# Two graph attention layers over 16 graphs on one core: weight preparation and the second graph's front moved, dummy matmuls added, last projection and sums split, order within joints changed

**Profile.** The page is one execution under the profiler, slowest core; times in us unless marked ns, Lnnn a source line. Parts: engine busy times, 40 slices in busy tenths (PEclk is TensorE's granted clock), DMA queues, the critical chain, the costliest instruction groups (busy, mean ns, idle before and its releaser), DMA issues.

```text
span 1232.7 us, 30486 instructions
## 1 busy us (share of the span) xinstructions
PE 1131.1 (92%) x12272; PEld 975.9 (79%) x12464; DVE 951.6 (77%) x2217; ACT 706.4 (57%) x1330; POOL 470.8 (38%) x559
## 2 busy tenths in 40 slices
PE   4668999999999999999999999999999999999876
PEld 2456879788887989888787978888797888878665
DVE  4477878796978879696887879698787969788472
ACT  3546657475575747566565756666574755756210
POOL 2333433443442444444343443434334434423200
PEclk9878999999999999999999999999999999999897
DMA  5010010111110011111001011100101110000000
GB/s 183 19 35 3 18 51 19 36 36 36 35 36 18 20 35 36 35 36 36 18 20 52 19 36 36 36 26 13 50 20 35 36 36 18 3 18 2 5 15 17
DMA packets 27962, 37.99 MB, mean 31 GB/s; under 512 B 1456, under 2 KB 18992, under 8 KB 27824
## 3 DMA queue, kind: packets, MB, share of 16 engines
q1 hardware_dynamic: 27824, 36.05, 9.1%
HBM read 27.66 MB, written 8.39 MB: 29 GB/s over the span
## 4 chain that ended last, share of the span: by engine, by line
PE 69%; DVE 14%; ACT 8%; issue 7%; POOL 1%; DMA 1%; POOLq 0%; ACTq 0%; DVEq 0%
PE b_banks L1109 13%; PE a_o L1093 13%; PE b_banks L1121 9%; PE a_o L1079 7%; PE b_banks L983 4%; PE b_banks L984 4%; PE b_banks L985 4%; DVE weights L771 4%; ACT SIGN L469 3%; PE b_banks L1130 2%; PE a_g L1054 2%; PE a_o L1002 2%; PE b_banks L1054 2%; DVE y_store L716 1%; PE b_banks L975 1%
## 5 line engine op out<-in xcount | busy, mean ns | idle before, releaser
L469 ACT ACTIVATE SIGN<-a_g,NEGR 128x512 int8<-128x512 f32 x512 | 310.0, 695 | 23.8 <-PE a_g L1054 23.8
L1109 PE MATMUL b_banks<-V,weights 128*128 128x129 f32 x2048 | 239.1, 275 | 0.8 <-DVE V L742 0.8
L1109 PEld LDWEIGHTS b_banks<-V,weights 128*128 128x128 f32 x2048 | 237.3, 192 | 3.0 <-issue 1.2
L1093 PE MATMUL a_o<-v_store,HIGH 128*128 128x66 bf16 x2048 | 206.8, 195 | 15.7 <-DVE HIGH L754 15.7
L1093 PE MATMUL a_o<-rest_store,HIGH 128*128 128x66 bf16 x2048 | 206.4, 195 | 0.0
L1093 PE MATMUL a_o<-LOW,HIGH 128*128 128x66 bf16 x2048 | 205.9, 194 | 0.0
L1093 PEld LDWEIGHTS a_o<-LOW,HIGH 128*128 128x128 fp8e4 x2048 | 192.9, 98 | 0.0
L1093 PEld LDWEIGHTS a_o<-rest_store,HIGH 128*128 128x128 fp8e4 x2048 | 192.6, 97 | 0.0
L1093 PEld LDWEIGHTS a_o<-v_store,HIGH 128*128 128x128 fp8e4 x2048 | 191.5, 97 | 0.0
L771 DVE SCALAR_TENSOR_TENSOR weights<-b_banks,SC_b,MASK 128x512 f32<-128x512 f32 x256 | 173.9, 739 | 0.6
L1121 PE MATMUL b_banks<-V,weights 128*128 128x257 f32 x512 | 124.4, 392 | 9.2 <-DVE weights L771 9.2
(11 more groups left out here) (168 smaller groups left out, 2460.7 us busy)
## 6 DMA issues: line engine op xcount, KB each, us to landing
ADJ<-in_adj_dram SPq DMA_DIRECT2D x16, 1024.0 KB, 5.4
X<-in_x_dram SPq DMA_DIRECT2D x16, 512.0 KB, 3.9
out_dram<-OUT SPq DMA_DIRECT2D x16, 512.0 KB, 3.0
V<-in_L_gnn_W_dram SPq DMA_DIRECT2D x2, 512.0 KB, 8.3
WP<-in_L_gnn_W_proj_dram SPq DMA_DIRECT2D x1, 256.0 KB
weights<-in_L_gnn_W_att_dram SPq DMA_DIRECT2D x1, 256.0 KB
weights<-in_L_gnn_att_dst_dram SPq DMA_DIRECT2D x1, 256.0 KB, 8.8
weights<-in_L_gnn_att_src_dram SPq DMA_DIRECT2D x1, 256.0 KB, 8.8
```

The source lines that it names most:

```text
L469: ins = act.activation(SIGN[h % 2][:, b, :], a_g.t[:], ACT.Sign, bias=NEGR[:, b, h:h + 1])
L1093: ins = pe.matmul(bk.t[:, at:at + 2 * C0], HIGH[h % 2][:, j, b * P:(b + 1) * P].bitcast(F8), PARTS[k][:, j, h], start=(j == 0 and k == 0), ...
L1109: ins = pe.matmul(bk.t[:, at:at + F1 + 1], W[(p + h) % 2][:, j, b * P:(b + 1) * P], V1[:, j, h, :], start=(j == 0), stop=(j == NB - 1))
```

**Timings so far.**

| | before |
|---|---|
| median of three runs | 1236.52 us (1235.32 to 1239.7) |
| profiled execution, its own time | 1234.78 us |
| span in the trace | 1232.7 us |
| PE busy | 1131.1 us (92%) |
| DVE busy | 951.6 us (77%) |
| ACT busy | 706.4 us (57%) |
| POOL busy | 470.8 us (38%) |
| chain that ended last | PE 69%, DVE 14%, ACT 8%, issue 7% |
| PE busy tenths in 40 slices | 4668999999999999999999999999999999999876 |
| granted TensorE clock, tenths, same slices | 9878999999999999999999999999999999999897 |

**Reference program.**

```python
h = jnp.maximum(_layernorm(x, axis=-1), 0.0)
x = x + _L0_gnn_ref(h, adj, L0_gnn_W_proj, L0_gnn_W_att, L0_gnn_b_att)   # 8 heads, softmax over neighbours
h = jnp.maximum(_layernorm(x, axis=-1), 0.0)
x = x + _L1_gnn_ref(adj, h, W1, att_src1, att_dst1, b1, W2, att_src2, att_dst2, b2)
...
def gat_layer(x, mask, W, a_src, a_dst, bias, concat):
    xl = (x @ W).reshape(B, N, H, F)
    asrc = jnp.einsum('bnhf,hf->bnh', xl, a_src)
    adst = jnp.einsum('bnhf,hf->bnh', xl, a_dst)
    e = jax.nn.leaky_relu(asrc[:, :, None, :] + adst[:, None, :, :], NEG_SLOPE)
    e = jnp.where(mask[..., None], e, NEG_INF)
    attn = jax.nn.softmax(e, axis=1)
    out = jnp.einsum('bsdh,bshf->bdhf', attn, xl)
...
h = jax.nn.elu(gat_layer(x, mask, W1, att_src1, att_dst1, b1, concat=True))
h = gat_layer(h, mask, W2, att_src2, att_dst2, b2, concat=False)
```

**Modification.** Diff line numbers are those of the kernel before.

- DVE folds and splits the weights of layer 1 at other places: W1 at the end of the first joint, W2 within the heads of the second. The copies of the high parts go to ACT (`weights_high`, in the first joint).
- The front of graph 1 up to its score rows (statistics, normalization, transposes, score rows, bounds) is issued in the first joint instead of the second; its exponentials come at head 1 of the second joint.
- `keep_warm(count)` issues matmuls of the identity with itself whose output nobody reads: 100 before the first joint and 8 to 40 at places in the first two.
- In the last two joints `project2` runs its first three factor blocks (k = 0 to 2) for output blocks 0, 1 and 3 before the last ELU block is there, and `sums2_pair` computes output blocks 0 and 1 together, block j of the weights at a time, released by each block of weights. In the joint before last the statistics of layer 1's front stand ahead of `top_c`.
- In every joint: `signs(7)` on ACT ahead of `elu_exp(3)`; `weights_a(7)` on DVE ahead of `elu(3)`; the copy of graph nx's first transposed half ahead of `elu_high(2)` on ACT; `spread_top_c` on PE ahead of `project0(nx, 0)`; `outputs0(na, 1)` on DVE behind `top_c` and `differences_c`; the gate's high part (`gate_high`) in a function of its own.

```diff
@@ -226,6 +226,7 @@
...
         s_w = {"a": signal("weights_a", H0), "b": signal("weights_b", H1 + 1)}
+        s_wc = signal("weights_c_blocks", NB - 1)
         s_pv = {"a": signal("sums_a", H0), "b": signal("sums_b", H1 + 1)}
@@ -345,6 +346,8 @@
...
                 pool.wait_ge(s_none.sem, s_none.after(n, 1))
+                if not started(n):
+                    pool.wait_ge(a_m.full.sem, a_m.full.after(1, 2))
                 pool.tensor_tensor(XN[:], RM[:].unsqueeze(1).to_broadcast([P, NB, D]),
@@ -379,12 +382,16 @@
...
                     x1b(nb, pb)
-                if A:
+                if A and Bt:
                     x_and_mean(na, pa)
-                if NX:
+                if NX and nx != 1:
                     rstd_of("a", nx)
+                if nx == 0:
+                    rstd_of("a", 1)
                 if A:
                     combine(na, 0)
+                if A and not Bt:
+                    x_and_mean(na, pa)
                 for h in range(H1):
@@ -411,7 +418,7 @@
...
                 act.wait_ge(s_shift[t].sem, s_shift[t].after(n, 1))
-                if t == "a" and started(n):
+                if t == "a" and n >= 2:
                     act.wait_ge(s_xm.sem, s_xm.after(n - 1, 1))
@@ -439,8 +446,17 @@
...
                                scale=SLOPE - 1.0).then_inc(s_g[t].sem, 1)
+            def gate_high(t, n):
+                nh = heads[t]
                 act.wait_ge(s_g[t].sem, s_g[t].after(n, 1))
                 act.activation(GS[t][0:nh, :], Z[t][0:nh, :], ACT.Copy).then_inc(s_gh[t].sem, 1)
+            def weights_high():
+                act.wait_ge(wb_in.sem, wb_in.after(0, 16 * 8))
+                act.activation(W_high["b"][:], W1, ACT.Copy).then_inc(split_w["b"].sem, 1)
+                act.activation(W_high["c"][:, :, 0:F2], W2, ACT.Copy).then_inc(split_w["c"].sem, 1)
 
@@ -511,6 +527,7 @@
...
                     row_exps("b", nb, b_m, 2)
+                    gate_high("b", nb)
                 if A:
@@ -520,7 +537,9 @@
...
                 for h in range(H1):
-                    if NX and h == 2:
+                    if nx == 1 and h == 1:
+                        row_exps("a", nx, a_m, 3)
+                    if NX and nx != 1 and h == 2:
                         act.wait_ge(x_in[px].sem, x_in[px].after(nx, 16 - 8 * px))
@@ -528,23 +547,28 @@
...
                         signs(na, h + 3)
+                    if NX and nx != 1 and h == H1 - 1:
+                        h_transposed("a", nx, 0, a_m, 1)
                     if Bt and h >= 1:
                         elu_high(nb, h - 1)
-                    if NX and h == 2:
+                    if NX and nx != 1 and h == 2:
                         normalize("a", nx, X[px], (2, 3))
-                if NX:
-                    h_transposed("a", nx, 0, a_m, 1)
-                if NX:
+                if NX and nx != 1:
                     h_transposed("a", nx, 1, a_m, 2)
+                if A:
+                    signs(na, 7)
                 if Bt:
...
                 if A:
-                    signs(na, 7)
                     head_sums(na, 5)
...
                 if NX:
-                    row_exps("a", nx, a_m, 3)
+                    if nx != 1:
+                        row_exps("a", nx, a_m, 3)
+                    gate_high("a", nx)
+                if nx == 0:
+                    weights_high()
                 if Bt:
@@ -555,6 +579,11 @@
...
                     mean_row(nx)
+                if nx == 0:
+                    act.wait_ge(x_in[1].sem, x_in[1].after(1, 8))
+                    normalize("a", 1, X[1], range(NB))
+                    h_transposed("a", 1, 0, a_m, 1)
+                    h_transposed("a", 1, 1, a_m, 2)
                 if A:
@@ -600,7 +629,6 @@
...
                 dve.wait_ge(folded[t].sem, folded[t].after(0, 2))
-                dve.tensor_copy(w_high, w).then_inc(split_w[t].sem, 1)
                 dve.tensor_copy(att_high, att).then_inc(split_w[t].sem, 1)
@@ -769,6 +797,8 @@
...
                     ins = dve.scalar_tensor_tensor(W[q][:, b, :], b_g.t[:], ratio, MASK[n % 3][:, b, :], ALU.max, ALU.mult)
+                    if h == H1 and b < NB - 1:
+                        ins.then_inc(s_wc.sem, 1)
                 ins.then_inc(s_w["b"].sem, 1)
@@ -877,42 +907,53 @@
...
                         weights_a(na, h + 3)
-                    if NX and h == 0:
+                    if NX and nx != 1 and h == 0:
                         mean_shift("a", nx)
-                    if h >= 2 and A and not Bt:
-                        fold("bc"[h - 2], 0)
-                        fold("bc"[h - 2], 1)
-                        split_weights("bc"[h - 2])
+                    if nx == 1 and h < 2:
+                        fold("c", h)
+                    if nx == 1 and h == 2:
+                        split_weights("c")
                 if A:
...
                     elu_low(nb, 2)
+                if A:
+                    weights_a(na, 7)
+                if Bt:
                     elu(nb, 3)
-                if A:
-                    weights_a(na, 7)
-                if NX:
+                if NX and nx != 1:
                     if not started(nx):
...
                     bounds("a", nx, a_m, 3)
+                if A and not NX:
+                    outputs0(na, 1)
+                    dve.wait_ge(s_x1.sem, s_x1.after(na, 2))
+                    statistics("b", na, X1[pa])
+                    mean_shift("b", na)
                 if NX:
                     mask(nx)
-                if A:
-                    outputs0(na, 1)
+                if nx == 0:
+                    dve.wait_ge(x_in[1].sem, x_in[1].after(1, 8))
+                    statistics("a", 1, X[1])
                 if Bt:
...
                     differences_c(nb)
+                if A and NX:
+                    outputs0(na, 1)
                 if NX:
...
                     weights_b(nb, pb, H1)
-                if A:
+                if A and NX:
                     dve.wait_ge(s_x1.sem, s_x1.after(na, 2))
...
                     values0(nx, 0)
-                if A:
+                if nx == 0:
+                    mean_shift("a", 1)
+                if A and NX:
                     mean_shift("b", na)
@@ -937,6 +978,11 @@
...
                     diagonal(nx)
+                if nx == 0:
+                    bounds("a", 1, a_m, 3)
+                    fold("b", 0)
+                    fold("b", 1)
+                    split_weights("b")
 
@@ -975,10 +1021,10 @@
...
 
-            def project(out, src, t, nk, b):
+            def project(out, src, t, ks, nk, b):
 
                 high, low = src
-                for k in range(nk):
+                for k in ks:
                     hb, lb = high[:, k, b * P:(b + 1) * P], low[:, k, b * P:(b + 1) * P]
@@ -1007,15 +1053,18 @@
...
                 claim(bk, n, 1 + b // 2)
-                project(bk.t[:], HT_b, "b", KB, b).then_inc(bk.full.sem, 1)
-
-            def project2(n, b):
+                project(bk.t[:], HT_b, "b", range(KB), KB, b).then_inc(bk.full.sem, 1)
+            def project2(n, b, ks):
                 bk = b_c[b]
-                if bk is b_g:
-                    pe.wait_ge(s_w["b"].sem, s_w["b"].after(n, H1))
-                else:
-                    claim(bk, n, (7, 7, 2 + H1)[b])
-                project(bk.t[:, 0:F2 + 2], GT, "c", FB, b).then_inc(bk.full.sem, 1)
+                if ks[0] == 0:
+                    if bk is b_g:
+                        pe.wait_ge(s_w["b"].sem, s_w["b"].after(n, H1))
+                    else:
+                        claim(bk, n, (7, 7, 2 + H1)[b])
+                ins = project(bk.t[:, 0:F2 + 2], GT, "c", ks, FB, b)
+                if ks[-1] == FB - 1:
+                    ins.then_inc(bk.full.sem, 1)
 
@@ -1122,6 +1171,26 @@
...
 
+            def sums2_pair(n, p):
+                for bk, used in zip(b_c, (8, 8, 3 + H1, 1)):
+                    pe.wait_ge(bk.free.sem, bk.free.after(n, used))
+                for j in range(NB):
+                    if j < NB - 1:
+                        pe.wait_ge(s_wc.sem, s_wc.after(n, j + 1))
+                    else:
+                        pe.wait_ge(s_w["b"].sem, s_w["b"].after(n, H1 + 1))
+                    for b in range(2):
+                        ins = pe.matmul(b_c[b].t[:, 0:F2 + 1], W[(p + H1) % 2][:, j, b * P:(b + 1) * P], V2[:, j, :],
+                                        start=(j == 0), stop=(j == NB - 1))
+                        if j == NB - 1:
+                            ins.then_inc(s_block.sem, 1)
+            def keep_warm(count):
+                for _ in range(count):
+                    pe.matmul(b_m.t[:, 0:P], identb[:], identb[:], start=True, stop=True)
             def transpose_y(n, h):
@@ -1152,6 +1221,9 @@
...
                     all_lows(na, (3,))
+                if A and not Bt:
+                    keep_warm(24)
+                if A:
                     spread_a(na, 1)
@@ -1169,11 +1241,13 @@
...
```

(55 more changed lines are left out.)

**Effect.** Run time went down by 3.0%.

The changed kernel took 1200.88 us in the median of four runs (1198.93 to 1202.7), the kernel before 1238.11 us on the same chip (1235.32 to 1242.01). The ratio is 0.9697, 95% interval 0.9661 to 0.9732: 3.0% faster.

The account below looks back on a forecast made before the run. Bounds: TensorE with three short waits in the steady joints, DVE's folds in the second, latency between engines in the last two. 1236.5 - 13 - 12 - 8 = 1203.5 us; predicted 1204 us, between 1190 and 1222 us.

Parts of the forecast that it names:

- The steady joints: 13 steady joints, TensorE: the gate wait of 0.8 us goes, waits of 0.5 and 0.3 us shrink; 13 of 21 us saved.
- Before the third joint: Second joint, DVE: 13.2 us of layer 1 weight folds leave the chain, so it ends about 12 us earlier.
- The delay of the first joint: First joint: graph 1's front moves in and delays its sums by perhaps 5 us, which the second joint gets back.
- adds little: At the start: the warm clock, granted at 0.7 to 0.8 in the second to fourth slice before, adds little gain.
- The last two joints: 27 of 48 projection matmuls fill a 4.0 us wait, two 2.8 us waits lose about 2 us each; 8 us.
- latency between engines: Last two joints: what was taken to bound the kernel there, instead of TensorE or DVE.
- The rival of 1252 us: Each joint: signs(7) on the ELU path delays the second projection by 2.8 us, 36 us against 20 saved; slower: 0.04.

**Why the prediction was right.**

The changed kernel took 1200.88 us where 1204 us was forecast (1190 to 1222), 3.0% less than the kernel before (ratio 0.9697, interval 0.9661 to 0.9732), so the prediction was right in its direction and in the size of its three terms; in the last term two errors cancelled. The main cause is waits taken off the path at three places: the gate's wait of TensorE in each joint with three graphs, DVE's weight folds in the second joint, and TensorE's wait for the last ELU block in the last joint. By the traces, whose span fell from 1232.7 to 1200.7 us, 13.0 us went before the third joint, 11.5 us in the 14 joints with three graphs, and 7.5 us in the last two. Some 19 of the 32.0 us are time in which no matmul of the result ran; the other 13 are matmuls of the result that were busy for less time, most of them before the third joint (7.4 us less) and in the last joint (3.3 us less). The mean granted clock rose from 0.84 to 0.86 in the one and from 0.86 to 0.94 in the other; how much of the 13 us that explains was not worked out.

**The steady joints: 13 us forecast, 11.5 us measured.** The step was that three short waits of TensorE (0.8, 0.5 and 0.3 us) shrink, the gate's by spreading the top score one projection earlier. The gate's is the one that counts: with the order of before put back for the gate alone, on TensorE and on DVE, the median joint went from 69.80 to 70.63 us and the ratio to 0.9777, so 0.83 of the 1.02 us that a median joint got shorter come from there. The forecast named only TensorE's part. The traces suggest that DVE's part is needed too, though neither was tried alone: with the outputs of layer 0 ahead of it, the top score came 0.8 us after the second projection's last matmul, and without them at once. The wait of 0.5 us for head 7's weights vanished too, but a new one of 0.73 us for the last ELU block took its place. The prediction named that delay and guessed it from four signs on ACT ahead of the exponential. The trace shows more on DVE: the HIGH of head 7 (its masked signs, written by `weights_a(7)`), now ahead of the ELU, took 1.70 us instead of 0.68 us while GpSimd's addition into X ran from 554.38 to 556.05 us, and the ELU began at 556.52 us although its exponential was ready at 555.45 us. With the ELU ahead of head 7 again on both ACT and DVE, as before, the wait was at HIGH again, with 1.0 us, the median joint 69.97 us and the ratio 0.9699: this reordering, forecast as a part of the gain, is worth 0.18 us a joint and nothing that the times show. The move of the copy whose wait of 0.3 us also went was not tried alone. The Trainium skill, SBUF — State Buffer, section "SBUF: two separate sides", calls the port pair that DVE and GpSimd share an exclusive lock, held for the whole instruction, for a DVE operation with two SBUF inputs or in a 2-port perf mode. The ends agree with it: the DVE instruction that started while X ran ended 0.3 to 0.6 us behind the end of X in all three orders. No row says in which mode the ELU's operation, with one SBUF input, ran. The joints with three graphs are 14 and not 13; the forecast took 13 from a count of waits in a window that began at 165 us. At the median gain 14 joints would have given 14.3 us; two longer joints of the profiled execution, whose cause is open, took most of the difference back, so that 11.5 us lies near the forecast in part by chance.

**Before the third joint: 12 us forecast, 13.0 us measured.** The step was that 13.2 us of weight folds leave the chain of the second joint and that graph 1's front costs the first joint some 5 us. (Of the 13.2 us 1.9 are a head's HIGH and gaps between the folds, so the work itself is 11.3 us.) With the folds alone put back into the second joint, that joint ended 10.1 us later and the ratio was 0.9769: the folds carry this term. The delay of the first joint was oversized: graph 0's sums began at 36.30 us instead of 34.94 us, 1.4 us later, because the 100 dummy matmuls ahead of it paid for much of the front. Four score-row matmuls took 1.93 us behind them and 3.65 us before the change, 1.9 times as long, near the step between the two levels of the clock, 2.4 and 1.2 GHz; the granted clock reads 1.00 in that stretch of both traces, so here the durations tell and not the column. Without any dummies the sums began at 39.87 us, but the second joint ended only 1.8 us later and the ratio was 0.9731, so that the forecast's "adds little" holds for the stretch. The Trainium skill, TensorE: Matmul & The Clock Gate, section "What's actually happening", says that the throttled state is the default and that activity releases it; the two durations agree. What is left of the 13.0 us, some 1.1 us (13.0 - 10.1 - 1.8), can be the move of graph 1's front or that of the high parts' copies from DVE to ACT (1.4 us on the chain before); neither was tried alone.

**The last two joints: 8 us forecast, 7.5 us measured, with two errors that cancelled.** The forecast gave the last joint the wait of 4.0 us and about 2 us of overlap in the sums, and the joint before last about 2 us. The last joint gained 8.7 us. From the start of the last ELU block's low part to the end of the second projection it took 9.9 us before and 4.1 us after, 5.8 us less: the 27 matmuls moved into the wait filled it, and the other 21 took 0.12 us each at a granted clock of 1.00, where 26 of the 48 had taken 0.21 us at 0.50. From there to the end of the sums it was 2.9 us less. With the split of the projection and the pairing of the sums undone, the last joint took 68.8 us instead of 59.9 us and the ratio was 0.9775. The joint before last lost 1.2 us instead of gaining: there the change put the statistics of the last graph ahead of the top score on DVE, and these wait for GpSimd's sums, so TensorE idled 7.6 us behind its last projection. With the statistics put behind the top score again, that wait was 0.3 us, the joint took 66.1 instead of 73.1 us and the ratio was 0.9651, the lowest of all. The clock is not the reason: the 16 matmuls behind the wait took 5.73 us with it and 6.72 us without it, both partly at a granted clock of 0.50. The prediction saw "latency between engines" there, but did not ask what an in-order engine waits for in front of the urgent instruction. So the sum of 8 us was met by luck.

**The rival of 1252 us fell.** It held that the signs in front of the last exponential push their full 2.8 us into each joint. The new wait was 0.73 us: head 7's signs began at 552.46 us, 1.6 us before TensorE's transposition for the last ELU block ended (554.05 us), so the exponential began 0.7 us behind that end instead of at once.

**What to carry to other kernels.**

Where one engine is 97% busy (869 of 895 us in the kernel before, from 165 to 1060 us), its remaining waits can be read off a list and add up: a dependent round trip belongs ahead of enough independent work to cover it, and 0.8 us in each of 14 joints was worth 10 to 11 us. On an in-order queue, an instruction that waits for a slow neighbour must not stand ahead of one that releases the busiest engine (7 us in one joint here). At the ends, fill a wait of TensorE with real partial products: in the last joint here they saved their own time, and the matmuls behind them took 0.12 instead of 0.21 us. A sum of the right size doesn't prove its parts: the term of the last two joints came out right although both of its joints were misjudged.

**What was new about the hardware.**

- A DVE instruction that starts while GpSimd's 128x512 fp32 addition runs ends behind it: `HIGH<-SIGN,MASKT` 1.70 us against 0.68 us, the ELU's TENSOR_SCALAR 1.01 and 1.50 us against 0.41 us.
- 100 dummy 128x128 bf16 matmuls took 7.25 us from 3.31 us on and ended as the first real operand was there, so they delayed nothing (the first transposition started at 10.62 us, against 10.92 us before). All 220 dummies together were worth 4.2 us, with intervals that overlap.
- In the joint before last the 16 matmuls of the pair of output blocks took 5.73 us behind a wait of 7.6 us and 6.72 us where that wait was 0.3 us, against 3.75 us in the steady joints. The granted clock fell to 0.50 in both kernels, in the second one where no wait of TensorE before it was longer than 1.5 us.
